# A DLRM tower with a CIN: masks and a burst of moments placed later in odd blocks, and five look-ups replaced by gathers

### What does this kernel compute?

```python
# 2048 samples, 39 fields, 16 numbers for each field; tables of 1000 to 125000 rows
e = jnp.stack([tbl_0[ids[:, 0]], tbl_1[ids[:, 1]], ..., tbl_38[ids[:, 38]]], axis=1)

def _cin(inputs, weights):          # W0 (39*39, 128), W1 (39*128, 128)
    X0 = inputs
    Xi = inputs
    res = []
    for W in weights:
        mi = Xi.shape[1]
        z = jnp.einsum('bmd,bnd->bdmn', X0, Xi)
        z = z.reshape(z.shape[0], z.shape[1], M0 * mi)
        Xi = jnp.einsum('bdp,po->bod', z, W)
        res.append(Xi)
    res = jnp.concatenate(res, axis=1)
    return jnp.sum(res, axis=-1)

h = jnp.concatenate([_cin(e, [W0, W1]), dense_ctx], axis=1)
h = jnp.maximum(h @ W_top1 + b_top1, 0.0)
h = jnp.maximum(h @ W_top2 + b_top2, 0.0)
y = h @ W_top3
```

### Which lines change?

Three things change in the order of the work. The two masks of an odd block, both at step 3, go to steps 4 and 5. The first burst of moments in an odd block goes from step 4 to step 6; even blocks keep steps 4 and 9. Tiles 11 to 15 have one look-up batch in place of two: the ids, distance, one-hot, four-field look-up, choice and reduction of the second batch are left out for them, and GpSimd gathers 35 fields in place of 31.

```diff
-TILE_BATCHES = [6, 2] + [2] * (TILES - 2)
+TILE_BATCHES = [6, 2] + [2] * 9 + [1] * 5
...
-MOMENTS_AT = (4, 9)
-LEFT_AT = 9
+MOMENTS_AT = ((4, 9), (6, 9))
 LEFT_PRODUCT_AT = 8
-MASKS_AT = 3
+MASKS_AT = 4
...
     table = (DISTANCE_AT, HOT_AT, LOOK_AT, CHOOSE_AT)[places]
-    return (tile, table.index(at)) if at in table and 2 <= tile < TILES else None
+    return (tile, table.index(at)) if at in table and 2 <= tile < TILES and table.index(at) < TILE_BATCHES[tile] else None
...
-                    for i in range(2):
+                    for i in range(TILE_BATCHES[tile_of(block) + 2]):
                         load_wide(tile_of(block) + 2, i)
...
-                act.wait_ge(gathered[tile // 2 % 2][tile % 2], GATHERED[tile % 4] + GATHERED[-1] * (tile // 4))
+                act.wait_ge(gathered[tile // 2 % 2][tile % 2], sum(GATHERED[tile % 4:tile + 1:4]))
...
-                    if odd and step == MASKS_AT:
-                        for i in range(STRIP_SAMPLES):
-                            fill_diagonal(tile, i)
-                    if step in MOMENTS_AT and block:
-                        store_moments(HALVES * (block - 1) + MOMENTS_AT.index(step))
+                    if odd and 0 <= step - MASKS_AT < STRIP_SAMPLES:
+                        fill_diagonal(tile, step - MASKS_AT)
+                    if step in MOMENTS_AT[block % 2] and block:
+                        store_moments(HALVES * (block - 1) + MOMENTS_AT[block % 2].index(step))
...
-                    if step in MOMENTS_AT and block:
-                        sum_moments(HALVES * (block - 1) + MOMENTS_AT.index(step))
-                    if step == LEFT_AT:
+                    if step in MOMENTS_AT[block % 2] and block:
+                        sum_moments(HALVES * (block - 1) + MOMENTS_AT[block % 2].index(step))
+                    if step == MOMENTS_AT[block % 2][1]:
                         cin1_left(block)
```

### What did one profiled run look like?

The page is one execution under the profiler, slowest core; times in us unless marked ns, Lnnn a source line. Parts: engine busy times, 40 slices in busy tenths (PEclk is TensorE's granted clock), DMA queues, the critical chain, the costliest instruction groups (busy, mean ns, idle before and its releaser), DMA issues.

```text
span 804.9 us, 18492 instructions
## 1 busy us (share of the span) xinstructions
PE 748.4 (93%) x7738; PEld 708.4 (88%) x7738; DVE 364.3 (45%) x546; ACT 300.3 (37%) x444; POOL 499.9 (62%) x487
## 2 busy tenths in 40 slices
PE   3546999999999999999999999999999999999988
PEld 2546999999999999999999999999999999999977
DVE  4525564545444454445445454445445444534310
ACT  1323463432426252342525243252615334152221
POOL 6777777777777777777777777777777720000000
PEclk9978999999999999999999999999999999999999
DMA  8795767475663746475573737566483745436000
GB/s 203 285 145 132 127 159 130 135 128 147 91 171 42 188 80 141 119 112 161 61 190 50 160 98 128 148 78 177 47 192 78 126 132 108 130 48 170 20 2 0
DMA packets 114344, 97.39 MB, mean 121 GB/s; under 512 B 81191, under 2 KB 89439, under 8 KB 114006
## 3 DMA queue, kind: packets, MB, share of 16 engines
q1 hardware_dynamic: 32758, 82.01, 36.1%
q10 hardware_dynamic: 66048, 10.23, 12.5%
q0 software_dynamic: 15456, 3.99, 6.6%
HBM read 26.03 MB, written 5.12 MB: 39 GB/s over the span
## 4 chain that ended last, share of the span: by engine, by line
PE 79%; ACT 9%; DMA 4%; SPq 3%; issue 2%; ACTq 1%; DVE 1%; DVEq 0%
PE cin_ps L725 37%; PE cin_bank L762 14%; PE mom_ps L749 8%; ACT rows L413 6%; PE cin_ps L736 4%; PE turn_bank L778 3%; PE turn_bank L787 3%; PE turn_bank L710 3%; PE turn_bank L695 3%; DMA slots<-in_looked_ids 2%; SPq L307 2%; DMA slots<-cols 1%; ACT cols L436 1%; ACT distance L396 1%; PE turn_bank L794 1%
## 5 line engine op out<-in xcount | busy, mean ns | idle before, releaser
L379 POOL DMA_INDIRECT emb<-in_tbl,ids_sb x483 | 499.7, 1035 | 150.4 <-issue 146.9
L725 PE MATMUL cin_ps<-w_sb,pairs 128*128 128x128 f32 x3072 | 396.8, 278 | 15.8 <-DVE pairs L582 15.8
L725 PEld LDWEIGHTS cin_ps<-w_sb,pairs 128*128 128x128 f32 x3072 | 369.6, 194 | 25.3 <-issue 12.0
L582 DVE TENSOR_TENSOR pairs<-cols,slots 128x512 f32<-128x512 f32 x192 | 131.9, 691 | 228.4 <-PE cin_ps L725 169.4
L582 DVE TENSOR_TENSOR pairs<-slots 128x512 f32<-128x512 f32 x192 | 131.2, 690 | 145.1 <-PE cin_ps L725 144.2
L449 ACT COPY moments<-mom_ps 128x1280 f32<-128x1280 f32 x64 | 78.5, 1226 | 260.0 <-PE mom_ps L749 252.7
L762 PE MATMUL cin_bank<-moments,w_sb 128*128 128x128 f32 x1248 | 175.3, 278 | 0.0
L762 PEld LDWEIGHTS cin_bank<-moments,w_sb 128*128 128x128 f32 x1248 | 155.9, 193 | 3.1
L749 PE MATMUL mom_ps<-diag,x_sb 32*128 32x80 f32 x2048 | 72.5, 278 | 1.5 <-ACT moments L449 1.5
L749 PEld LDWEIGHTS mom_ps<-diag,x_sb 32*128 32x128 f32 x2048 | 62.9, 186 | 9.2 <-issue 1.6
L443 ACT COPY x_sb<-cin_ps 128x512 f32<-128x512 f32 x64 | 37.6, 587 | 80.9 <-PE cin_ps L725 80.9
(11 more groups left out here) (76 smaller groups left out, 297.7 us busy)
## 6 DMA issues: line engine op xcount, KB each, us to landing
slots<-cols SPq DMA_DIRECT2D x224, 156.0 KB
slots<-cols SPq DMA_DIRECT2D x64, 200.0 KB
wide_ids<-in_looked_ids SPq DMA_DIRECT2D x32, 256.0 KB
emb<-in_tbl,ids_sb POOLq DMA_INDIRECT x483
left_in<-cols SPq DMA_DIRECT2D x64, 112.0 KB
turned_rows<-rows ACTq DMA_DIRECT2D x16, 312.0 KB
x0t<-turned_rows ACTq DMA_DIRECT2D x16, 312.0 KB
left_in<-cols SPq DMA_DIRECT2D x64, 78.0 KB
```

The costliest lines, as they stand in the source:

```text
L379: pool.indirect_dma_start(out=emb[:, s % 2, t, f * DIM:(f + 1) * DIM], out_offset=None, in_=tables[f], in_offset=bass.IndirectOffsetOnAxis ...
L582: nc.vector.tensor_tensor(pairs[:, n % PAIR_BUFS, :], slot[x], slot[y], ALU.mult).then_inc(pairs_done, 1)
L725: last = mm(cin1_ps[half][:, j * OUT:(j + 1) * OUT], pairs[:, n % PAIR_BUFS, j * P:(j + 1) * P], w0_sb[:, group, :], start=(group == 0 and ...
```

### What were the times without the change?

| what | before |
|---|---|
| median of 3 runs | 808.88 us |
| profiled execution, its own time | 806.71 us |
| its span in the trace | 804.9 us |
| TensorE matmuls busy | 748.4 us (93%) |
| VectorE / ScalarE / GpSimd busy | 364.3 / 300.3 / 499.9 us (45% / 37% / 62%) |
| TensorE waiting for column copies (L695 for L436) | 12.4 us, 14 times, longest 2.9 |
| TensorE waiting for pairs (L725 for L582) | 15.8 us, 4 times, longest 11.0 |

### What did the forecast say?

The prediction took TensorE, busy 93% of the span, to bound the kernel where the change acts. Its terms, 4.45 + 0.8 = 5.2 us, took 808.9 to 803.7; it predicted 803.9 us, between 801.9 and 806.3.

### Did it help?

Faster: a run takes 0.7% less time than it did.

The changed kernel takes 802.1 us in the median (7 runs, 800.78 to 806.27) beside 808.29 us for the kernel before (7 runs, 805.6 to 810.32). The ratio is 0.993, with a 95% interval of 0.9906 to 0.9954: 5.7 us faster, between 3.7 and 7.6. (The two medians lie 6.2 us apart; the 5.7 goes by the ratio, which has the interval.)

What follows compares the result with a forecast made beforehand.

Steps and rivals of the forecast that it cites:

- The look-ups' price: TensorE, tiles 11 to 15: five second look-ups removed at 0.89 us each, worth 4.45 us.
- The gathers: GpSimd: 20 added gathers of 1.34 us cost nothing; last moves to 677, rows needed about 707, leaving 30 us.
- The moved masks and burst: Odd blocks: columns finish about 1.06 us sooner, slot transfers start with them; TensorE's 0.84 us wait gives 0.8 us.
- The slower side: Fourth turn or burst waits about 0.7 us in 15 tiles: 10.5 us back, 814 us; slower by over 0.5%: 0.04.

### Why was the prediction right, and where a step missed?

**The main cause.** The change is 5.7 us faster (ratio 0.993, 0.9906 to 0.9954; 808.29 to 802.1 us) because TensorE, which bounds the kernel at 93% busy, no longer runs five look-ups. Each was four float32 matmuls with operands of 125 x 128, 8 instructions and 0.89 us of TensorE's order. With the look-ups' part of the change alone the kernel took 804.42 us (ratio 0.9958, 0.9941 to 0.9974). With the full change and nothing but four matmuls of the same shape put back into each of the five blocks it took 807.66 us (ratio 0.9986, 0.9966 to 1.0005): the gain was gone, though VectorE's choices and reductions and ScalarE's distances stayed away. In the traces the look-ups make 4.20 us of the difference; the rest lies within the measurement's interval.

**The look-ups' price.** The prediction took 0.89 us from the distance of two weight loads and counted 5 x 0.89 = 4.45 us. A tile got shorter by 0.90, 0.92, 0.88, 0.90 and 0.60 us, 4.20 in all. This term was right; the 0.3 us that the fifth tile lacks was not foreseen and belongs to the last section.

**The gathers.** The prediction held that 20 more gathers were free, since GpSimd was ahead by 30 us. They were: without them the kernel took 802.46 us, with 226.67 us over the five tiles (226.64 with them). The margin was smaller than said, 24 us. The prediction set the last gather, at 677 us, against the time at which the kernel before first reads tile 15's rows, about 707 (its trace has 707.9). The changed kernel is 3.7 us ahead there, at 704.2 us, and its last gather ends at 680.2.

**The moved masks and burst.** This is the step that missed. The prediction reasoned that the fourth quarter's turn, no longer behind the burst, ends the columns sooner, that the slot transfers start sooner with them, and that TensorE's wait of 0.84 us at the start of block 2 goes away: 0.8 us. The first two links held. In the full change the transfers' issue begins 9.80 us after tile 1's first turn in place of 11.56, and in a later tile the fourth turn starts 6.95 us after the first in place of 8.2. The third link did not. VectorE waits for these transfers twice: the first wait ends sooner, 16.63 us after that turn in place of 18.73, but the second, behind which TensorE waits, ends at 21.61 in place of 21.84, and TensorE still waits 0.47 us. The other traces say the same: that second wait ends at 21.84 and 21.81 us in the two kernels without the moves, and at 21.61, 22.01, 21.88 and 21.70 in the four with them. From tile 1's first turn to tile 2's, where the 0.8 us should have been gained, it is 40.00 and 39.97 us without the moves and 39.77, 40.17, 40.04 and 39.86 with them; from tile 1 to tile 10, 404.23 twice without, and 403.95, 404.36, 404.24 and 404.09 with. In the mean of the traces the term was worth less than 0.1 us, and the 0.28 us that the changed kernel's own trace gains ahead of tile 10 is within their scatter. In timed runs the moves alone gave a ratio of 0.9988 (0.9973 to 1.0003), which is no clear difference. The prediction took an earlier start of a transfer for an equally earlier end.

What holds the end of the second group of transfers stays open. The load of the DMA engines doesn't tell the kernels apart: in the two stretches of 7 us from 9 us after tile 1's first turn the 16 DMA engines of the core are busy 65% and 77% before the change and 75% and 84% after it, but 64% and 85% in a kernel without the moves, and 64% to 68% and 85% to 89% in the three others with them. The Trainium skill, in "DMA: Bandwidth & Descriptors", section "Issuing engines are not separate DMA queues", says that transfers started by the scalar, sync and gpsimd engines end up on the same 16 DMA engines and interleave. That gathers or row transfers held back the slot transfers in this way is possible, and no run here shows it.

**The slower side.** It said that the burst had covered the third column copy, and that without it the fourth turn would wait some 0.7 us in every tile. It does not. The turns' total wait with the moves alone is 12.4 us, as before, because a first-layer step of 0.89 us, and in later tiles 0.67 us of the second layer, still lie between two turns, and the third copy, no longer behind the masks' 1.5 us on ScalarE, ends in that time. In tile 13 of the changed kernel that copy ends 1.2 us after the start of the third turn, and the fourth turn starts 2.0 us after it. With the moves alone the steady tiles keep their 45.75 and 46.45 us within 0.03.

**The sum and the measured time.** The forecast of 803.9 us lies inside the measured 3.7 to 7.6 us less. Its own sum, 5.2 us less, gives 803.7, and no step accounts for the 0.2. Of the two terms the 4.45 was right and the 0.8 was not; that the total came nearer to 5.7 than 4.45 alone would have is luck. The two parts alone measured 3.4 and 1.0 us less, 4.4 together, and the trace gives 0.28 + 4.20 = 4.5 us. The 1.2 us by which the timed ratio goes beyond that (1.5 beyond the 4.20) is within its interval, and no trace has a place for it. The timed runs leave one question: with the look-ups gone, the two kernels with the moves took 802.1 and 802.46 us (the latter without the 20 gathers) and the one without the moves 804.42, some 2 us more, where the traces give the moves nothing. The intervals of the ratios overlap (0.9906 to 0.9954 and 0.9941 to 0.9974), so this may be chance; it stays open. The changed kernel's own trace is just 3.3 us shorter than the one before, as it lost 0.83 us before the first turn and 0.33 us at the end, where the change does nothing.

### What carries over to other kernels?

Where one engine is busy nine tenths of a steady stretch, price what is removed by the distance between the starts of its instructions around it (here 0.89 us), multiply by the count, and add nothing for the other engines' part. Work may be shifted to an engine that runs ahead as long as its last item still ends before its first reader, so compare the two times at the end of the run, at the reader's first instruction. An earlier start of a transfer is worth something only as far as its end, and the wait behind it, come earlier (here the start came 1.5 to 1.8 us sooner and the last wait ended as before); read the end of the wait from a common event, not the start of the issue.

### What did the runs show of the hardware that was not expected?

**A copy that comes 0.3 us late, once.** In every kernel in which tiles 11 to 15 have one look-up batch, the wait between the first two turns of tile 14 was 0.3 us longer: 1.02 us after the change, in the timeline:

```profile
664.68 0.55 PE L693 MATMUL turn_bank<-ident_sb,rows 128*128 128x128 f32 x3 [1.02 <-ACT cols L435]
```

It is 1.01, 1.00 and 1.01 us in the kernels with the look-ups' part alone, with the matmuls put back and without the gathers, and 0.73 and 0.74 in the kernel before and with the moves alone. In the changed kernel ScalarE's part of it, tile 13 and tile 14:

```profile
618.27 0.53 ACTq L418 DMA_DIRECT2D turned_rows<-rows  x1
618.89 0.58 ACT L435 COPY cols<-turn_bank 128x512 f32<-128x512 f32 x1 [0.65 <-ACT rows L412]
...
663.13 0.52 ACTq L418 DMA_DIRECT2D turned_rows<-rows  x1
664.04 0.58 ACT L435 COPY cols<-turn_bank 128x512 f32<-128x512 f32 x1 [0.94 <-DVE pairs L580]
```

The copy starts 0.09 us after the end of the issue in tile 13 and 0.39 us after it in tile 14. The releaser named there, VectorE's pairs, is a wait whose value was reached long before. What delays ScalarE in this place stays open; it is the 0.3 us that the fifth tile lacks.

**The end of the kernel is not the same from trace to trace.** From the start of the last burst to the start of the last copy the six traces show 22.12 (before), 22.45 (after), 22.44 (the look-ups' part alone), 23.30 (the moves alone), 22.45 (the matmuls put back) and 23.30 us (no extra gathers) for the same work. TensorE waits for the moments just ahead of this stretch, 1.51 us, and again after the last burst, 1.49 us (1.47 in the two longest), and near the second wait its granted clock falls. Windows of the kernel before from the last burst on (us, busy times with instruction counts of PE, PEld, DVE, ACT and POOL, granted clock, DMA share, GB/s):

```profile
780.90:783.90 3.00, 1.50 (x34) 1.28 (x35) 0.00 (x0) 1.76 (x4) 0.00 (x0) 0.82 0.00 0
783.90:788.90 5.00, 5.00 (x37) 4.92 (x35) 0.00 (x0) 0.00 (x0) 0.00 (x0) 0.76 0.02 3
788.90:793.90 5.00, 5.00 (x47) 5.00 (x47) 0.00 (x0) 0.00 (x0) 0.00 (x0) 1.00 0.00 0
```

Of the changed kernel:

```profile
777.30:780.30 3.00, 1.51 (x36) 1.35 (x37) 0.00 (x0) 1.74 (x4) 0.00 (x0) 1.00 0.00 0
780.30:785.30 5.00, 5.00 (x32) 5.00 (x31) 0.00 (x0) 0.00 (x0) 0.00 (x0) 0.66 0.00 0
```

And with the moves alone:

```profile
780.70:783.70 3.00, 1.79 (x32) 1.60 (x32) 0.00 (x0) 1.34 (x3) 0.00 (x0) 0.56 0.00 0
783.70:788.70 5.00, 4.71 (x26) 4.55 (x27) 0.00 (x0) 0.45 (x2) 0.00 (x0) 0.58 0.02 3
```

The clock falls at a different point in each: in the kernel before during the second wait (0.82 in its first window, though the burst took its usual 1.13 us), in the changed kernel behind it (1.00 in the first window), and with the moves alone already in the burst, which took 1.79 us. In the five microseconds of the second window the mean granted clock is 0.76, 0.66 and 0.58, a mixture of full speed (2.4 GHz) and half (1.2 GHz; a window of the kernel before from 783.00 to 786.00 reads 0.50), and TensorE gets through 37, 32 and 26 matmul instructions; with the clock back at 1.00 it is 47 (the kernel before, third window). The Trainium skill, "TensorE: Matmul & The Clock Gate", section "Part 1: The HAM clock gate (the "warmup" mystery)", names these two levels and says that the number of matmuls that run slow at a kernel's start varies from run to run of one kernel. This case's traces agree on the two levels, and show such a variation from trace to trace at the kernel's end. A single trace's span therefore carries about a microsecond that no change made (and the time to tile 1's first turn, 75.57 to 76.76 us in the six traces, another), which is why the tiles' distances, and not the spans, were compared here.
